# Turns of h by bank, a copy less before the aggregations, and a new order of steps in a four-layer graph kernel

## The chip, the cores and the metric

One core of one Trainium2 chip runs the whole kernel. The metric is device microseconds of one execution; a figure for a kernel is the median of several executions.

## What is computed

`x` is 32 x 256 x 512 in fp32, `adj` is 256 x 256. Four layers follow one another, each on `h = relu(layernorm(x))` and each added to `x`:

```
layer 0:  att = softmax(leaky(q[:,None,:] + k[:,:,None]));  x += relu(adj @ (h @ att^T) + bm)
layer 1:  z_l, z_g, v = h W_lang^T, h W_grav^T, h W_V^T
          K = gate * rownorm(relu(cos(z_l)) * adj_off) + (1 - gate) * rownorm(exp(-d2(z_g)/2s^2) * adj_off)
          x += (K v) W_O^T
layer 2:  x += adj^T-weighted h + bias     (W = adj * adj)
layer 3:  as layer 1 with its own weights
```

Layers 1 and 3 are the heavy ones. Products are made of fp16 pairs (a high part and a low part), three matmuls for one product.

## The kernel before

The 32 samples go in 16 pairs, and the two samples of a pair sit in two slots, `a` and `b`. Each slot has its own SBUF buffers (`xs_a`, `t_ln_a`, `hT_a`, ...) and four of the eight PSUM banks. While one slot is in one layer, the other is in another, so that the engines have work of both.

Every engine executes a list of steps that is written out by hand in the table `ORDER` (L33 to L143): for each engine a "head" (weights and the first pair), a "loop" (run 13 times) and a "tail". A name such as `b1G0` is a slot, a layer, a kind and a number; a small letter means the pair before the current one, a capital the current one. `run` (L451) looks each step up and emits it; steps wait for each other through semaphores alone. Each engine is strictly in order: a step that waits holds everything behind it on its engine.

The steps that matter here, with their functions:

- `BS` and `ST` on VectorE (DVE in the profile): `statistics` (L994, bn_stats of each row half `ct`) and `mean_and_variance` (L1006): a one-column copy `carry` (L1008), two bn_aggr (L1010), `var_in` (L1012). GpSimd (POOL) raises it to -1/2 (L1308), and `N`, `normalise` (L1015, L1023), makes `t_ln`, one tensor_scalar for each `ct`; each tells `t_done`.
- `T` on TensorE (PE): `turn` (L578) turns `t_ln` into two PSUM banks. The four blocks of row half 0 go first (two into each bank), then a wait for row half 1 and its four blocks. `T0` and `T1` on ScalarE (ACT) and on VectorE (L867, L1084) make the high and low fp16 part of `hT` out of bank 0 and bank 1. `G` and `L` (`project`, L588) multiply `hT` with W_grav and W_lang.
- `GG`, `GL` (`gram`, L620), `TG`, `TL` (`add_turned`), `RL` (`norm_rows`, L659), `V` (`values`, L666), `KT` (`turn_k`, L685), `Y` (`apply`, L693) finish layers 1 and 3; between `RL` and `KT` VectorE makes the mixed kernel (`RW`, `RL`, `BG`, `K`).
- `QA`, `AH`, `QK`, `AT`, `OT` are layer 0 on TensorE: q and k, `adj h`, the rows of q and k (L540, L542), the attention products (L557 to L561), and the turn of its result (`turn_out`, L573). `QK` waits for `ptl_done`, the low part of `adj h` that VectorE makes in `AH` (L1040).
- `S` is layer 2 (`support`, L708), and `add_2` (L1181, L1183) on VectorE adds it.
- `M` and `X` on the SyncE queue load weights and samples; `W..` steps of the head prepare the weights.

## Time and profile before

| | |
|---|---|
| median of 3 executions | 1963.32 us (1963.2 to 1964.47) |
| the profiled execution | 1963.62 us |
| its span, first to last instruction | 1961.9 us |
| TensorE busy | 1904.8 us (97% of the span) |
| VectorE busy | 1588.9 us (81%) |
| ScalarE busy | 961.4 us (49%) |
| granted TensorE clock, mean | 0.996 |

Times of rows are microseconds from the start of the span. A busy TensorE row means matmuls that follow one another without a gap; what it waits for stands in brackets. TensorE works nearly without a pause here, so time can come only from its waits, which are short and many.

### The profile page before, as it was taken

The numbers are of one execution on the slowest core, as the hardware profiler recorded it, in microseconds if no ns is written. First come the engines' busy times: TensorE is split into PE (matmuls) and PEld (weight loads), VectorE is DVE, ScalarE is ACT, GpSimd is POOL, SyncE is SP. The second block draws the span as 40 slices with busy tenths as digits, with TensorE's granted clock in tenths as the row PEclk, the third lists the DMA queues.
The fourth block names the chain that finished last, engine by engine and source line by source line (L and its number), as shares of the span: only waits on it lengthen the run. The fifth ranks groups of instructions, "written<-read, shape, count | busy, mean of one in ns | idle before, by whom it ended". The sixth has DMA issues, their size and how long they took to land.

```text
span 1961.9 us, 36621 instructions
## 1 busy us (share of the span) xinstructions
PE 1904.8 (97%) x14598; PEld 1405.6 (72%) x14598; DVE 1588.9 (81%) x4411; ACT 961.4 (49%) x1894; POOL 147.3 (8%) x206
## 2 busy tenths in 40 slices
...
DMA packets 23738, 44.82 MB, mean 23 GB/s; under 512 B 2704, under 2 KB 2960, under 8 KB 23568
## 3 DMA queue, kind: packets, MB, share of 16 engines
...
q14 instruction: 54, 0.44, 0.1%
...
## 4 chain that ended last, share of the span: by engine, by line
PE 74%; DVE 18%; ACT 3%; issue 2%; POOL 2%; POOLq 0%; DVEq 0%
PE bank_a L615 13%; PE bank_b L615 12%; PE bank_b L680 8%; PE bank_a L680 8%; PE bank_a L637 6%; PE bank_b L637 6%; PE bank_b L497 4%; DVE stats_a L1002 3%; PE bank_a L497 2%; PE bank_b L797 1%; PE bank_a L653 1%; PE bank_a L557 1%; PE bank_a L558 1%; PE bank_b L653 1%; DVE xs_b L1176 1%
## 5 line engine op out<-in xcount | busy, mean ns | idle before, releaser
L680 PE MATMUL bank_a<-w_vo_h,hT_a 128*128 128x512 f16 x512 | 168.0, 379 | 0.0
L680 PE MATMUL bank_b<-w_vo_h,hT_b 128*128 128x512 f16 x512 | 167.9, 379 | 0.0
L615 PE MATMUL bank_b<-hT_b,w_grav_h 128*128 128x256 f16 x704 | 127.0, 274 | 0.9 <-ACT hT_b L869 0.9
L615 PE MATMUL bank_a<-hT_a,w_lang_h 128*128 128x256 f16 x704 | 127.9, 273 | 0.0
L615 PE MATMUL bank_b<-hT_b,w_lang_h 128*128 128x256 f16 x704 | 126.1, 273 | 0.0
L615 PE MATMUL bank_a<-hT_a,w_grav_h 128*128 128x256 f16 x704 | 125.7, 272 | 0.0
L615 PE MATMUL bank_b<-hT_b,w_grav_l 128*128 128x256 f16 x448 | 104.5, 274 | 0.8 <-DVE hT_b L1086 0.8
L615 PE MATMUL bank_a<-hT_a,w_grav_l 128*128 128x256 f16 x448 | 103.5, 272 | 0.0
L615 PE MATMUL bank_b<-hT_b,w_lang_l 128*128 128x256 f16 x448 | 103.0, 273 | 0.0
L615 PE MATMUL bank_a<-hT_a,w_lang_l 128*128 128x256 f16 x448 | 103.0, 272 | 0.0
L680 PE MATMUL bank_a<-w_vo_l,hT_a 128*128 128x512 f16 x256 | 97.0, 379 | 0.0
L680 PE MATMUL bank_b<-w_vo_l,hT_b 128*128 128x512 f16 x256 | 97.0, 379 | 0.0
L680 PEld LDWEIGHTS bank_b<-w_vo_h,hT_b 128*128 128x128 f16 x512 | 50.1, 98 | 51.3
L680 PEld LDWEIGHTS bank_a<-w_vo_h,hT_a 128*128 128x128 f16 x512 | 50.1, 98 | 51.0
L875 ACT ACTIVATE zg_b<-bank_b 128x512 f16<-128x512 f32 x64 | 38.1, 596 | 97.9 <-PE bank_b L615 97.9
L497 PE MATMUL bank_b<-vh_b,zl_b 128*128 128x512 f16 x256 | 81.5, 380 | 2.8 <-DVE zg_b L1164 2.8
L497 PE MATMUL bank_a<-vh_a,zl_a 128*128 128x512 f16 x256 | 81.4, 379 | 0.1
L859 ACT ACTIVATE tmp_a<-bank_a,rs_a 128x256 f32<-128x256 f32 x32 | 13.4, 470 | 130.6 <-DVE rs_a L1069 130.6
L1093 DVE SCALAR_TENSOR_TENSOR zg_b<-bank_b,zg_b 128x512 f16<-128x512 f32 x64 | 42.7, 685 | 42.0 <-ACT zg_b L875 41.9
L615 PEld LDWEIGHTS bank_b<-hT_b,w_grav_h 128*128 128x128 f16 x704 | 69.2, 98 | 9.5 <-ACT hT_b L869 1.4
L1308 POOL TENSOR_TENSOR rstd_b<-var_in_b,minus_half 128x2 f32<-128x2 f32 x48 | 38.9, 810 | 494.5 <-DVE var_in_b L1012 494.5
L615 PEld LDWEIGHTS bank_b<-hT_b,w_lang_h 128*128 128x128 f16 x704 | 68.9, 98 | 8.0
...
## 6 DMA issues: line engine op xcount, KB each, us to landing
...
```

Of the source, the lines that this page charges most:

```text
L497: mm = pe.matmul(to, left(a, t), right(b, t), start=start and n == 0, stop=stop and n == len(sums) - 1, skip_group_check=shared)
L557: pe.matmul(bank[s][mt][:, 0:C + 1], left, PT[s][0][:, nt, 0:C + 1], start=nt == 0, stop=False)
L558: pe.matmul(bank[s][mt][:, 0:C], left, PT[s][1][:, nt, :], start=False, stop=False)
L615: mm = pe.matmul(to, block, hT[s][part][:, dt, :], start=part == 0 and e == 0 and n == 0, stop=part == 1 and n == DT - 1, skip_group_check ...
L637: mm = pe.matmul(to[:, nt * C:(nt + 1) * C], u[s][part][:, et, nt * P:(nt + 1) * P], hT[s][0][:, et, :], start=part == 0 and nt == 0 and e ...
L653: mm = pe.matmul(to[:, nt * C + mt * P:nt * C + (mt + 1) * P], half[s][:, mt, nt * P:(nt + 1) * P], ident[:], is_transpose=True, start=Fal ...
L680: mm = pe.matmul(bank[s][1 + half][:], hT[s][a][:, dt, half * P:(half + 1) * P], w[b][:, dt, :], start=dt == 0 and a == b, stop=dt == DT - ...
L797: mm = pe.matmul(tile_bank(job * DT + dt)[:], staging[job % 4][kt // 2][:, kt % 2, dt * P:(dt + 1) * P], wo_t[kt], start=kt == 0, stop=kt ...
L875: act.activation(z[s][0][:, 2 * half:2 * half + 2, :], bank[s][b0 + half][:], ACT.Copy, scale=1.0 / H_SCALE).then_inc(zh_done[s], 1)
L1002: a = dve.bn_stats(stats[s][:, f, ct, :], (xin if f else xs)[s][:, ct, :])
L1093: dve.scalar_tensor_tensor(z[s][1][:, 2 * half:2 * half + 2, :], bank[s][b0 + half][:], 1.0 / H_SCALE, z[s][0][:, 2 * half:2 * half + 2, : ...
L1308: pool.tensor_tensor(rstd[s][:, 0, :], var_in[s][:, 0, :], minus_half[:], ALU.pow).then_inc(rstd_done[s], 1)
```

## The change

Three edits. `turn` goes bank by bank: both row halves' two blocks of bank 0, then those of bank 1; the wait for row half 1 now stands behind two transposes instead of four, and each bank tells `hT_ps` when it is full. The copy `carry` in `mean_and_variance` is gone with its buffer. All lists of `ORDER` except the loads are rewritten; the steps are the same ones, except that the four last steps of the attention move across the seam between the parts (the loop of TensorE begins at `A0QA` and ends with `B0AT3`).

```diff
             def turn(s, j, layer, n):
 
-                for ct in range(CT):
-                    pe.wait_ge(t_done[s], t_done.at(j, 2 * (layer - 1) + ct + 1))
-                    for dt in range(DT):
-                        mm = pe.transpose(bank[s][dt // 2][:, (dt % 2) * C + ct * P:(dt % 2) * C + (ct + 1) * P],
-                                          t_ln[s][:, ct, dt * P:(dt + 1) * P], ident[:])
-                        if ct == CT - 1 and dt % 2 == 1:
-                            mm.then_inc(hT_ps[s], 1)
+                for b in range(2):
+                    for ct in range(CT):
+                        if b == 0:
+                            pe.wait_ge(t_done[s], t_done.at(j, 2 * (layer - 1) + ct + 1))
+                        for dt in (2 * b, 2 * b + 1):
+                            mm = pe.transpose(bank[s][b][:, (dt % 2) * C + ct * P:(dt % 2) * C + (ct + 1) * P],
+                                              t_ln[s][:, ct, dt * P:(dt + 1) * P], ident[:])
+                    mm.then_inc(hT_ps[s], 1)
...
             def mean_and_variance(s, j, layer, n):
                 f = int(layer == 0)
-                dve.tensor_copy(carry[s][:, f:f + 1], stats[s][:, f, 0, 0:1])
                 for ct in range(CT):
...
     "dve": { "head":
-            a0BS0 a0BS1 W0MX a0ST a0N W0SC W0SQ W0BP W0AD W1MX a0H0 a0H1 W1SC W0LO W2MX b0BS0 b0BS1 W2SC a0QM
+            a0BS0 a0BS1 a0ST a0N W0MX W0SC W0SQ W0BP W1MX W0AD W1SC a0H0 a0H1 W0LO W2MX W2SC a0QM a0AH0 a0AH1
...
     "pe": { "loop":
-            b1V2 b1V3 a3Y0 a3Y1 b1Y0 b1Y1 A0AT0 A0AT1 A0AT2 A0AT3 B0QA A0OT b2S B0AH0 B0AH1 A1T B0QK A1G0 A1G1
+            A0AT0 A0AT1 A0AT2 A0AT3 B0QA A0OT B0AH0 B0AH1 b2S A1T B0QK A1G0 A1G1 A1L0 b3T A1L1 b3G0 b3G1 b3L0
```

What the new lists do at three places, as the instructions stand in a row on an engine (the names are those above; `_a` and `_b` are the slots).

VectorE in the loop, from the low part of `adj h` of slot a (`A0AH`) to the normalising of slot a for layer 3 (`a3N`). Before:

```order
L1040 SCALAR_TENSOR_TENSOR PTl_a<-bank_a,PTh_a 128x512 x2
L1086 SCALAR_TENSOR_TENSOR hT_b<-bank_b,hT_b 128x512 x2
L1183 SCALAR_TENSOR_TENSOR xs_a<-bank_a,l_unscale,xs_a 128x512 x2
L1002 BN_STATS stats_b<-xin_b 128x6
L1002 BN_STATS stats_a<-xs_a 128x6 x2
L1008 COPY carry_a<-stats_a 128x1
L1010 BN_AGGR mv_a<-stats_a 128x2 x2
L1012 TENSOR_SCALAR var_in_a<-mv_a 128x2
L1050 TENSOR_REDUCE Q_a<-bank_a 128x1
```

and with the change:

```order
L1038 SCALAR_TENSOR_TENSOR PTl_a<-bank_a,PTh_a 128x512 x2
L1084 SCALAR_TENSOR_TENSOR hT_b<-bank_b,hT_b 128x512 x2
L1001 BN_STATS stats_b<-xin_b 128x6
L1048 TENSOR_REDUCE Q_a<-bank_a 128x1
L1049 TENSOR_SCALAR nQ_a<-Q_a 128x1
L1050 TENSOR_SCALAR qd_a<-qk_a,Q_a 128x4
L1091 SCALAR_TENSOR_TENSOR zg_b<-bank_b,zg_b 128x512
L1181 SCALAR_TENSOR_TENSOR xs_a<-bank_a,l_unscale,xs_a 128x512 x2
L1001 BN_STATS stats_a<-xs_a 128x6 x2
L1008 BN_AGGR mv_a<-stats_a 128x2 x2
L1010 TENSOR_SCALAR var_in_a<-mv_a 128x2
L1021 TENSOR_SCALAR t_ln_a<-xs_a,mv_a,rstd_a 128x512 x2
```

The maximum of q and one half of `zg_b` moved ahead of the statistics of slot a; before, they and the second statistics of `xin_b` stood between these and `t_ln_a`.

ScalarE in the loop, around the turned result of layer 0 of slot a (`r_a`, L864). Before:

```order
L859 ACTIVATE tmp_a<-bank_a,rs_a 128x256 x2
L816 ACTIVATE h_b<-t_ln_b 128x512 x2
L864 ACTIVATE r_a<-bank_a,bm_col,l_unscale 128x512
L825 ACTIVATE qk_b<-bank_b,qk_unscale 128x8
L864 ACTIVATE r_a<-bank_a,bm_col,l_unscale 128x512
```

and with the change:

```order
L815 ACTIVATE h_b<-t_ln_b 128x512 x2
L858 ACTIVATE tmp_a<-bank_a,rs_a 128x256 x2
L824 ACTIVATE qk_b<-bank_b,qk_unscale 128x8
L863 ACTIVATE r_a<-bank_a,bm_col,l_unscale 128x512 x2
L819 ACTIVATE PTh_b<-bank_b 128x2x256 x2
```

The high part of `h_b` and the copy of q and k now come before the two `r_a`, which stand together.

TensorE in the tail, from the last `gram` of slot a on. Before, slot a's chain up to its norm row (L662) went ahead of slot b's:

```order
L653 MATMUL bank_a<-ident,zl_a 128x128 x4
L662 MATMUL bank_a<-ident,rsl_a 128x128 x2
L637 MATMUL bank_b<-hT_b,zg_b 128x256 x16
L637 MATMUL bank_b<-hT_b,zl_b 128x256 x16
L653 MATMUL bank_b<-ident,zg_b 128x128 x4
L680 MATMUL bank_b<-w_vo_h,hT_b 128x512
L680 MATMUL bank_b<-w_vo_l,hT_b 128x512
L680 MATMUL bank_b<-w_vo_h,hT_b 128x512 x2
L680 MATMUL bank_b<-w_vo_l,hT_b 128x512
L680 MATMUL bank_b<-w_vo_h,hT_b 128x512
L653 MATMUL bank_b<-ident,zl_b 128x128 x4
L662 MATMUL bank_b<-ident,rsl_b 128x128 x2
```

and with the change:

```order
L636 MATMUL bank_a<-hT_a,zg_a 128x256 x16
L636 MATMUL bank_a<-hT_a,zl_a 128x256 x16
L636 MATMUL bank_b<-hT_b,zl_b 128x256 x16
L652 MATMUL bank_b<-ident,zg_b 128x128 x4
L679 MATMUL bank_b<-w_vo_h,hT_b 128x512
L679 MATMUL bank_b<-w_vo_l,hT_b 128x512
L679 MATMUL bank_b<-w_vo_h,hT_b 128x512 x2
L679 MATMUL bank_b<-w_vo_l,hT_b 128x512
L679 MATMUL bank_b<-w_vo_h,hT_b 128x512
L652 MATMUL bank_b<-ident,zl_b 128x128 x4
L661 MATMUL bank_b<-ident,rsl_b 128x128 x2
```

Slot a's turns, first values and norm row (`A3TG`, `A3V0`, `A3TL`, `A3RL`) went behind slot b's norm row and values; `A3V1` and `A3KT` went behind `B1Y1` and `B2S`.

## Rows read from the trace of the kernel before

**Rows 1.** The page, part 1, TensorE and the others.

```profile
PE 1904.8 (97%) x14598; PEld 1405.6 (72%) x14598; DVE 1588.9 (81%) x4411; ACT 961.4 (49%) x1894; POOL 147.3 (8%) x206
```

**Rows 2.** Who TensorE waited for, whole span: us in total, times, longest.

```profile
PE bank_b L540 <- DVE PTl_b L1040: 9.6, 15, 0.8
PE bank_a L540 <- DVE PTl_a L1040: 9.6, 15, 0.7
PE bank_b L573 <- DVE tmp_b L1074: 5.5, 16, 0.9
...
PE bank_a L573 <- DVE tmp_a L1074: 3.6, 15, 0.8
PE bank_b L557 <- ACT E_b L855: 3.1, 1, 3.1
```

**Rows 3.** Stretches: us, busy PE, PEld, DVE, ACT, POOL, clock, DMA, GB/s.

```profile
122.00:124.00 2.00, 2.00 (x8) 0.76 (x7) 2.00 (x5) 1.63 (x4) 0.41 (x1) 0.50 0.00 0
...
375.40:490.80 115.40, 113.61 (x896) 84.95 (x894) 96.66 (x269) 57.56 (x112) 9.01 (x12) 1.00 0.06 20
...
1920.00:1922.00 2.00, 2.00 (x6) 0.66 (x5) 0.00 (x0) 0.00 (x0) 0.00 (x0) 0.50 0.00 0
```

**Rows 4.** Timeline of PE in one round of the loop, first half.

```profile
1055.27 1.06 PE L573 MATMUL bank_b<-ident,tmp_b 128*128 128x128 f32 x8 [0.28 <-DVE tmp_b L1074]
...
1062.21 1.11 PE L583 MATMUL bank_b<-ident,t_ln_b 128*128 128x128 f32 x8
1063.96 0.29 PE L540 MATMUL bank_a<-ident,qm_a 128*128 128x128 f32 x1 [0.63 <-DVE PTl_a L1040]
...
1072.41 1.04 PE L583 MATMUL bank_a<-ident,t_ln_a 128*128 128x128 f32 x8
```

**Rows 5.** Timeline of DVE in the same half.

```profile
1059.93 0.15 DVE L1008 COPY carry_b<-stats_b 128x1 f32<-128x1 f32 x1
1060.00 0.24 DVE L1010 BATCH_NORM_AGGREGATE mv_b<-stats_b 128x2 f32<-128x6 f32 x2
...
1061.61 1.00 DVE L1023 TENSOR_SCALAR t_ln_b<-xs_b,mv_b,rstd_b 128x512 f32<-128x512 f32 x2 [0.52 <-POOL rstd_b L1308]
...
1070.53 1.28 DVE L1093 SCALAR_TENSOR_TENSOR zg_b<-bank_b,zg_b 128x512 f16<-128x512 f32 x2
1071.73 0.99 DVE L1023 TENSOR_SCALAR t_ln_a<-xs_a,mv_a,rstd_a 128x512 f32<-128x512 f32 x2
```

**Rows 6.** Groups of DVE instructions by line: count, busy, mean ns, idle before.

```profile
L1008 DVE COPY carry_a<-stats_a 128x1 f32<-128x1 f32 x64 | 9.8, 153 | 2.1
```

**Rows 7.** Timeline of ACT, second half of the round.

```profile
1114.08 0.78 ACT L864 ACTIVATE r_a<-bank_a,bm_col,l_unscale 128x512 f32<-128x512 f32 x1
1114.74 0.27 ACT L825 ACTIVATE qk_b<-bank_b,qk_unscale 128x8 f32<-128x8 f32 x1
1114.89 0.79 ACT L864 ACTIVATE r_a<-bank_a,bm_col,l_unscale 128x512 f32<-128x512 f32 x1
```

**Rows 8.** Timeline of DVE, second half of the round.

```profile
1114.96 1.45 DVE L1082 TENSOR_TENSOR xs_a<-r_a,xin_a 128x512 f32<-128x512 f32 x2
...
1118.95 1.00 DVE L1023 TENSOR_SCALAR t_ln_a<-xs_a,mv_a,rstd_a 128x512 f32<-128x512 f32 x2 [0.75 <-POOL rstd_a L1308]
```

**Rows 9.** Timeline of PE in the tail.

```profile
1901.80 0.43 PE L662 MATMUL bank_b<-ident,rsl_b 128*128 128x128 f32 x2
...
1906.15 0.83 PE L689 MATMUL bank_b<-ident,KK_b 128*128 128x128 f32 x4 [0.89 <-DVE KK_b L1158]
...
1919.10 0.61 PE L497 MATMUL bank_b<-h_b,adj_h 128*128 128x512 f16 x1 [3.67 <-ACT h_b L816]
```

**Rows 10.** The chain that ended last, a turn and a quarter of the values.

```profile
1839.40 1.29 PE bank_b L680 x6
1840.70 0.44 PE bank_b L653 x4
```

**Rows 11.** Timeline of PE in the head.

```profile
11.68 0.40 PE L751 MATMUL bank_b<-ident,abs_max 128*128 128x128 f32 x2 [0.84 <-DVE abs_max L1201]
...
29.87 0.68 PE L765 MATMUL bank_b<-t_ln_b 128*128 128x128 f32 x4 [0.89 <-ACT E_b L954]
```

**Rows 12.** Timeline of DVE in the head.

```profile
10.79 0.69 DVE L1199 TENSOR_REDUCE abs_max<-adj_sb 128x1 f32<-128x512 f32 x1
...
12.79 1.00 DVE L1023 TENSOR_SCALAR tmp_a<-xin_a,mv_a,rstd_a 128x512 f32<-128x512 f32 x2 [0.83 <-POOL rstd_a L1304]
```

More of the change, by code:

```diff
@@ L50 @@
             b1V1 a3Y0 a3Y1 b1KT b1V2 b1V3 A0AT0 b1Y0 b1Y1 B0QA A0AT1 A0AT2 A0AT3 A0OT B0AH0 B0AH1 b2S A1T B0QK
             A1G0 A1G1 A1L0 A1L1 b3T A1GG b3G0 b3G1 b3L0 b3L1 b3GG b3GL A1GL b3TG b3V0 b3TL b3RL A1TG A1V0 A1TL
-            A1RL A1V1 b3V1 b3KT b3V2 b3V3 A1KT A1V2 A1V3 b3Y0 b3Y1 A1Y0""",
+            A1RL A1V1 b3V1 b3KT b3V2 b3V3 A1KT A1V2 A1V3 b3Y0 b3Y1 A1Y0 A1Y1 B0AT0 B0AT1 B0AT2 B0AT3""",
         "loop": """
-            a1Y1 b0AT0 b0AT1 b0AT2 b0AT3 A0QA b0OT A0AH0 A0AH1 a2S b1T A0QK b1G0 b1G1 b1L0 b1L1 a3T b1GG a3G0
@@ L55 @@
-            a3G1 a3L0 a3L1 a3GG a3GL b1GL a3TG a3V0 a3TL a3RL b1TG b1V0 b1TL b1RL b1V1 a3V1 a3KT a3V2 a3V3 b1KT
-            b1V2 b1V3 a3Y0 a3Y1 b1Y0 b1Y1 A0AT0 A0AT1 A0AT2 A0AT3 B0QA A0OT b2S B0AH0 B0AH1 A1T B0QK A1G0 A1G1
-            A1L0 b3T A1L1 b3G0 b3G1 b3L0 b3L1 b3GG b3GL b3TG A1GG A1GL b3V0 b3TL b3RL A1TG A1V0 A1TL A1RL A1V1
-            b3V1 b3KT b3V2 b3V3 A1KT A1V2 A1V3 b3Y0 b3Y1 A1Y0""",
-        "tail": """
-            a1Y1 b0AT0 b0AT1 b0AT2 b0AT3 A0QA b0OT A0AH0 A0AH1 a2S b1T A0QK b1G0 b1G1 b1L0 b1L1 a3T b1GG a3G0
-            a3G1 a3L0 a3L1 a3GG a3GL b1GL a3TG a3V0 a3TL a3RL b1TG b1V0 b1TL b1RL b1V1 a3V1 a3KT a3V2 a3V3 b1KT
-            b1V2 b1V3 a3Y0 a3Y1 b1Y0 b1Y1 A0AT0 A0AT1 A0AT2 A0AT3 A0OT B0QA b2S B0AH0 A1T B0AH1 A1G0 A1G1 b3T
-            B0QK A1L0 A1L1 b3G0 b3G1 b3L0 b3L1 b3GG b3GL A1GG A1GL b3TG b3V0 b3TL b3RL A1TG A1V0 A1TL A1RL A1V1
-            b3V1 b3KT b3V2 b3V3 A1KT A1V2 A1V3 b3Y0 b3Y1 A1Y0 A1Y1 B0AT0 B0AT1 B0AT2 B0AT3 B0OT A2S B1T B1G0
-            B1G1 B1L0 A3T B1L1 A3G0 A3G1 A3L0 A3L1 A3GG A3GL A3TG A3V0 A3TL A3RL B1GG B1GL B1TG B1V0 B1TL B1RL
-            B1V1 A3V1 A3KT B1KT B1V2 B1V3 B1Y0 B1Y1 B2S A3V2 A3V3 B3T B3G0 B3G1 B3L0 B3L1 B3GG B3GL B3TG B3V0
-            B3TL B3RL A3Y0 B3V1 A3Y1 B3KT B3V2 B3V3 B3Y0 B3Y1""",
@@ new lines @@
+            A0QA b0OT A0AH0 A0AH1 a2S b1T A0QK b1G0 b1G1 b1L0 b1L1 a3T b1GG a3G0 a3G1 a3L0 a3L1 a3GG a3GL a3TG
+            b1GL a3V0 a3TL a3RL b1TG b1V0 b1TL b1RL b1V1 a3V1 a3KT a3V2 a3V3 b1KT b1V2 b1V3 a3Y0 a3Y1 b1Y0 b1Y1
+            A0AT0 A0AT1 A0AT2 A0AT3 B0QA A0OT B0AH0 B0AH1 b2S A1T B0QK A1G0 A1G1 A1L0 b3T A1L1 b3G0 b3G1 b3L0
+            b3L1 A1GG b3GG b3GL b3TG A1GL b3V0 b3TL b3RL A1TG A1V0 A1TL A1RL b3V1 A1V1 b3KT b3V2 b3V3 A1KT A1V2
+            A1V3 b3Y0 b3Y1 A1Y0 A1Y1 B0AT0 B0AT1 B0AT2 B0AT3""",
@@ new lines @@
+        "tail": """
+            A0QA b0OT A0AH0 A0AH1 a2S b1T A0QK b1G0 b1G1 b1L0 b1L1 a3T b1GG a3G0 a3G1 a3L0 a3L1 a3GG a3GL b1GL
+            a3TG a3V0 a3TL a3RL b1TG b1V0 b1TL b1RL a3V1 b1V1 a3KT a3V2 a3V3 b1KT b1V2 b1V3 a3Y0 a3Y1 b1Y0 b1Y1
+            A0AT0 A0AT1 A0AT2 A0AT3 A0OT b2S B0QA B0AH0 A1T B0AH1 A1G0 A1G1 b3T B0QK A1L0 A1L1 b3G0 b3G1 b3L0
+            A1GG b3L1 b3GG b3GL A1GL b3TG b3V0 b3TL b3RL A1TG A1V0 A1TL A1RL A1V1 b3V1 b3KT b3V2 b3V3 A1KT A1V2
+            A1V3 b3Y0 b3Y1 A1Y0 A1Y1 B0AT0 B0AT1 B0AT2 B0AT3 B0OT A2S B1T B1G0 B1G1 B1L0 A3T B1L1 B1GG A3G0 A3G1
+            A3L0 A3L1 A3GG A3GL B1GL B1TG B1V0 B1TL B1RL B1V1 A3TG A3V0 A3TL A3RL B1KT B1V2 B1V3 B1Y0 B1Y1 A3V1
+            B2S A3KT A3V2 A3V3 B3T B3G0 B3G1 B3L0 B3L1 B3GG B3GL B3TG B3V0 B3TL B3RL B3V1 A3Y0 A3Y1 B3KT B3V2
+            B3V3 B3Y0 B3Y1""",
```

124 lines of the change are left out of this document (61 added, 63 removed).

## The prediction

> **What bounds it now.** I read the page first: TensorE is busy 1904.8 us of a span of 1961.9 [rows 1], so no more than 57 us can be had without taking matmuls away, and the change takes none away. Next who TensorE waited for [rows 2]. Two steps of each round make half of its waits: the rows of q and k (L540), 0.64 us each, 30 times, 19.2 in all, and the turn of the attention's result (L573), 9.1 in all. Then the stretches: one round of the loop is 115.4 us, of which TensorE works 113.61 [rows 3]. The gap of 1.8 per round is the two L540 and the two L573 waits and nothing else. The loop is thus a full TensorE with four small holes; the rest of the 57 lies in the head and the tail, and there the granted clock also falls: 0.50, the level of 1.2 GHz, at 122 and at 1920 us [rows 3], both times behind a wait of over 3 us [rows 2, 9]. The timelines of one round then say what ends each hole. The L540 wait ends 0.15 after VectorE's second PTl, and that stands behind `t_ln`, which starts when GpSimd's rstd comes [rows 4, 5, 8]. So a hole shrinks by what the chain turned result, add, statistics, rstd, `t_ln`, PTl gets shorter, measured against TensorE's own clock.
>
> **The copy.** 128 copies of 0.153 us go [rows 6] (slot b has as many as slot a). The aggregation starts 0.07 behind the copy's start [rows 5], since small instructions overlap, so each is worth 0.07 where its chain is exposed and nothing elsewhere: VectorE is 81% busy and TensorE does not see it. Low end 0 (another wait covers it), high end 0.15 (its duration); I take 0.07, because the start of the aggregation is what the chain waits for. It is exposed once in front of each L540 and about three times in the tail; both are in the sums below.
> The Trainium skill (VectorE: DVE Perf Modes, "The DRAIN you can't avoid") says that a Vector instruction starts only when the pipe of the one before has emptied; by it each copy would cost its whole 0.15, and the sum below would be 2.6 us larger. The trace does not agree, by the 0.07.
>
> **The loop, first half** (slot b in layer 0's end, then layer 1). TensorE's list is the same up to L540. On VectorE the second h0 of slot a moves ahead of the statistics and the copy goes, which lets L1069 and L1074 start up to 0.12 earlier: the L573 hole of 0.28 [rows 4] becomes 0.16. The low part of the product `adj h` stays behind `t_ln_b`, so its hole keeps its shape, with 0.07 for the copy. L540 comes 0.12 + 0.07 = 0.19 earlier.
> Next is the turn for layer 3, `a3T`, at 1072.41, without a wait [rows 4]. `t_ln_a` stood at 1071.73 behind q's maximum, the second statistics of `xin_b` and both halves of `zg_b` (1.28 for the two) [rows 5]. Now only one half stands before it, but that one must wait for its matmuls; step by step (half a `zg_b` at 1066.7, the two adds and the statistics to 1070.2, aggregation, GpSimd) I get 1071.43. TensorE arrives at 1072.22. The eight transposes take 1.04 unhindered, 0.11 apart. The second row half of `t_ln_a` ends 1.00 after 1071.43 and needs 0.11 to be seen, at 1072.54; two transposes cover until 1072.44, four would have covered until 1072.66. So **the bank order costs 0.10 here**. At `b1T` it waits longer too, but in front of L540, which waits anyway; the work that hides it is PTl, and if PTl came earlier, up to 0.22 would show. The gain of the bank order, bank 0 full 0.22 earlier where both halves are ready, I cost at nothing: the projections of the loop wait for no `hT`, since L540 and other steps stand between. Net of this half: 0.09.
>
> **The loop, second half.** ScalarE's first `r_a` starts at 1114.08, right behind the two `h_b`, and q and k stand between the two `r_a`, so the second starts at 1114.89 [rows 7]; the adds at 1114.96 take 1.45 instead of 1.3 for it [rows 8]. In the new list `h_b` comes before the attention's `tmp_a` and q and k before both: first `r_a` at 1113.99, as soon as its bank is full, the second 0.66 behind it. Relative to TensorE, the statistics come 0.25 earlier, the copy gives 0.07, so `t_ln_a` of 1118.95 [rows 8] comes 0.32 earlier. Given back: one `add_2` (0.78 a piece) now stands between `t_ln_a` and the second PTl in place of the first PTl (0.60), 0.18 (if that add waits for `b2S`, which now runs behind `AH` on TensorE, it is more; I get its product 0.15 before it is asked for). The hole shrinks by about 0.15 to 0.2; I take 0.18. The cover of `b2S` is unchanged in length, the two steps only swap.
> A round gives 0.09 + 0.18 = 0.27. There are 13 rounds and the first part of the tail is one more: **14 x 0.27 = 3.8 us.** Ends: 0 (each list sets a new last arrival) and 25, all four holes gone.
>
> **The tail.** Before, slot b's norm row is at 1901.80 and its kernel's turn at 1906.15, with 0.89 of idle [rows 9]. What moves behind it, two turns of four matmuls (0.44 each), six products (1.29) [rows 10] and the two matmuls of the norm row (half a turn, 0.22), is 2.4 us, so slot b's chain starts 2.4 earlier, and these fill the time to its `KT`, with `B1V1` 3.7 of 4.35. Everything after `B1KT` hangs on slot b: two layer norms, layer 2, layer 3. Slot a's leftovers fill holes of 3.67 [rows 9] and after. Against it: VectorE's `A3BG` and `A3K` now sit between the two `B2H`, and the second waits for them, some 0.3. The copies give 0.2. Together **2.3 to 2.6, I take 2.5**; low end 0, high end 5 if the filler also keeps the clock up.
>
> **The head.** VectorE's list now has `a0ST a0N` before `W0MX`. The maximum of adj (at 10.79) comes after the normalising, which starts at 12.79 and takes 0.92 [rows 12]; with GpSimd free earlier, the maximum starts at about 12.95. The wait of 0.84 at 11.68 [rows 11] becomes 3.0: a loss of 2.2. The steps `W1SQ2` and `W1SQ3`, put later, let the 0.89 and another 0.3 go, so 1.1 stays. Before `b0AT0`, a hole of 3.1 [rows 2], the q maximum and the exponentials come 0.3 to 0.5 earlier. Net **loss 0.7**, between a gain of 2 and a loss of 3.
>
> **Sum:** 3.8 + 2.5 - 0.7 = 5.6 off the profiled execution's 1963.6, 1958.0; the median lies 0.3 below that execution, so **1957.8 us**. A measurement of this kernel can tell about 0.2%, 3.9 us, from no change.
>
> **Rivals.**
> (1) *The waits only move, and the clock takes the tail's gain.* The head's new hole of 3 us is as long as those after which the clock went to 0.50 [rows 2, 3]; a half-speed stretch like that at 122 costs about 2 us, and slot b's chain can also be met by VectorE's work for slot a. For it: each list was near a limit. Then the loop gives 2 and head and tail together cost 1 or nothing: 1962. The Trainium skill (TensorE: Matmul & The Clock Gate, "HAM oscillation — how this bites in real kernels") has the array fall to half clock after idle gaps between bursts; for the head that gives the same 1962, and the trace agrees so far as 122 and 1920 show it.
> (2) *Slower: the turn's second wait shows.* There are 64 turns in layers 1 and 3. If TensorE comes to each within 0.4 us of `t_ln`, the wait now stands 0.22 us nearer, and 64 x 0.22 = 14 us come on top: 1972. It decides as soon as the second half of `t_ln` arrives later than 0.22 behind TensorE. For it: `b1T` took 1.11, so was already touched, and `a3T` missed by nothing [rows 4]. Against: two of four turns stand before L540, and `b3T` has over half a microsecond.
> (3) *More gain.* The lists may remove most of the L540 holes, by an arrival that I took as fixed (the low part of `adj h` behind `t_ln`): half of 28 us goes, 1949.
> (4) *It does nothing* belongs to (1): a copy off the path, and equal lists otherwise.
>
> **Chances.** Forecast 0.58 (nearly all of it beyond 0.2%, 0.05 within), (1) and (4) 0.23, (2) 0.07, (3) 0.12. Faster 0.53 + 0.12 = 0.65; same 0.05 + 0.23 = 0.28; slower 0.07. The range runs from the forecast's end with a better tail and half of (3), 1951, to the upper end of (1), 1963.
>
> **What would show it.** L540 waits of about 0.6 in the first half and 0.45 in the second; L573 of slot b 0.16; the turn of `t_ln_a` for layer 3 about 1.15 long instead of 1.04; the head's L751 wait near 3 us; slot b's norm row 2.4 earlier against the end. I am wrong if the L540 waits are gone or larger, if L583 shows waits of its own, or if the head's wait drops the clock.

## The result and the profile after

| | before | after |
|---|---|---|
| median | 1963.41 us (1963.01 to 1964.79, 8 runs) | 1957.3 us (1956.53 to 1959.34, 8 runs) |
| the profiled execution | 1963.62 us | 1956.99 us |
| its span | 1961.9 us | 1955.2 us |
| TensorE busy | 1904.8 us | 1906.8 us |

The ratio is 0.9969, with a 95% interval of 0.9961 to 0.9978: the change takes off 6.1 us, or 0.3%. The forecast was 1957.8. The total is right within half a microsecond, but its terms are not, as the traces show.

The page of the changed kernel, part 1, the busy time and count of each engine, answers to [rows 1].

```profile
PE 1906.8 (98%) x14598; PEld 1406.2 (72%) x14598; DVE 1577.7 (81%) x4283; ACT 966.3 (49%) x1894; POOL 147.8 (8%) x206
```

VectorE has 128 instructions fewer, the copies. TensorE has the same number of matmuls and 2.0 us more of busy time. Next, who TensorE waited for in the changed kernel (us in total, times, longest), against [rows 2].

```profile
PE bank_b L538 <- DVE PTl_b L1038: 6.8, 14, 0.5
PE bank_a L538 <- DVE PTl_a L1038: 6.3, 15, 0.5
PE bank_b L571 <- DVE tmp_b L1072: 3.7, 16, 0.7
PE bank_b L495 <- ACT h_b L815: 3.6, 1, 3.6
PE bank_a L571 <- DVE tmp_a L1072: 3.5, 15, 0.8
...
PE bank_b L555 <- ACT E_b L854: 2.7, 1, 2.7
PE bank_b L750 <- DVE abs_max L1199: 2.4, 1, 2.4
```

The wait for `PTl` (L540 before, L538 now) fell from 19.2 to 13.1 us, and the wait for `tmp` from 9.1 to 7.2. These are 8 us, more than the whole change, and not the gain of the loop: a steady round got only 0.17 us shorter. Two rows of TensorE's timeline for one round, first half, say where the rest went; they answer to [rows 4].

```profile
1053.92 1.06 PE L571 MATMUL bank_b<-ident,tmp_b 128*128 128x128 f32 x8 [0.16 <-DVE tmp_b L1072]
...
1060.81 1.33 PE L583 MATMUL bank_b<-ident,t_ln_b 128*128 128x128 f32 x8
1062.55 0.29 PE L538 MATMUL bank_a<-ident,qm_a 128*128 128x128 f32 x1 [0.41 <-DVE PTl_a L1038]
...
1071.01 1.19 PE L583 MATMUL bank_a<-ident,t_ln_a 128*128 128x128 f32 x8
1072.03 1.91 PE L636 MATMUL bank_b<-hT_b,zg_b 128*128 128x256 f16 x16
```

The turn of slot b takes 1.33 where it took 1.11, and the wait behind it 0.41 where it was 0.63. From the start of the turn to L538 it is 1.74, and it was 1.75: what left the row of the wait stands in the row of the turn. A wait inside a group of matmuls that run close behind each other is shown in brackets nowhere; the group is longer instead. So from here on I compare **starts of steps**, not waits. Three marks cut the execution: the head, to the turn of slot b's first attention result; 15 rounds, to the same step of the last pair; the tail, to the end.

| | head | 15 rounds | tail | span |
|---|---|---|---|---|
| before | 131.7 | 1732.2 | 98.0 | 1961.9 |
| after | 131.8 | 1729.9 | 93.5 | 1955.2 |
| gained | -0.1 | 2.3 | 4.5 | 6.7 |

The tail gave two thirds. (The head ends, and the tail begins, at a mark and not where a list ends: the lists called "head" also cover the first of the 15 rounds, and the lists called "tail" the last.) Its rows on TensorE, against [rows 9]:

```profile
1896.56 0.43 PE L661 MATMUL bank_b<-ident,rsl_b 128*128 128x128 f32 x2
...
1900.90 0.83 PE L688 MATMUL bank_b<-ident,KK_b 128*128 128x128 f32 x4 [0.23 <-DVE KK_b L1156]
...
1913.79 0.61 PE L495 MATMUL bank_b<-h_b,adj_h 128*128 128x512 f16 x1 [3.56 <-ACT h_b L815]
...
1922.89 1.33 PE L583 MATMUL bank_b<-ident,t_ln_b 128*128 128x128 f32 x8 [1.33 <-DVE t_ln_b L1021]
```

The mark (L573, now L571) lies at 1863.9 before and at 1861.7 after. Slot b's norm row is 2.2 ahead there and 5.24 at L662/L661: 3.0 us come from the new order. Up to L583 it is 5.5 (L583 stood at 1928.39 with a wait of 1.79), and at the end 6.65. The last 1.1 lie behind that turn, where the clock differs. Stretches of both kernels, of before first: us, busy time of each engine, granted clock, DMA. 1930 to 1935 before and 1924 to 1929 after begin at nearly the same step.

```profile
1930.00:1935.00 5.00, 4.76 (x29) 3.36 (x30) 1.94 (x3) 1.01 (x2) 0.00 (x0) 0.66 0.01 3
```

```profile
1914.00:1919.00 5.00, 4.83 (x17) 1.89 (x16) 3.48 (x11) 1.92 (x5) 0.00 (x0) 0.69 0.00 0
...
1924.00:1929.00 5.00, 4.17 (x38) 3.34 (x36) 1.98 (x3) 1.50 (x3) 0.00 (x0) 1.00 0.02 3
```

A third stretch at the level of 1.2 GHz is gone; the two others, behind the holes of about 3 us that end at 120 and at 1914, are still there. The second of them is shorter, though: the clock was at 0.50 for 6.8 us from 1916.7 before, and for 3.4 us from 1913.7 after. What that is worth comes out of the run `after_old_head` below.

### The profile page after: what moved, and what is told of

It reads as the page before. It is cut to its first block, busy times and chain, and to the rows that moved or that the text cites. A ratio compares the mean times of both kernels' runs of the same rounds, so it can differ in the third digit from the quotient of the medians.

```text
span 1955.2 us, 36476 instructions
## 1 busy us (share of the span) xinstructions
PE 1906.8 (98%) x14598; PEld 1406.2 (72%) x14598; DVE 1577.7 (81%) x4283; ACT 966.3 (49%) x1894; POOL 147.8 (8%) x206
## 4 chain that ended last, share of the span: by engine, by line
PE 76%; DVE 18%; issue 2%; POOL 2%; ACT 1%; DMA 0%; DVEq 0%; SPq 0%; POOLq 0%
PE bank_a L614 13%; PE bank_b L614 12%; PE bank_a L679 8%; PE bank_b L679 8%; PE bank_a L636 6%; PE bank_b L636 6%; PE bank_b L495 4%; DVE stats_a L1001 3%; PE bank_a L495 3%; PE bank_b L764 2%; PE bank_b L796 1%; PE bank_a L652 1%; PE bank_a L555 1%; PE bank_a L556 1%; PE bank_b L652 1%
## 5 line engine op out<-in xcount | busy, mean ns | idle before, releaser
L815 ACT ACTIVATE h_b<-t_ln_b 128x512 f16<-128x512 f32 x32 | 18.5, 622 | 131.1 <-DVE t_ln_b L1021 131.1
L1021 DVE TENSOR_SCALAR t_ln_b<-xs_b,mv_b,rstd_b 128x512 f32<-128x512 f32 x96 | 48.2, 544 | 34.6 <-POOL rstd_b L1306 34.5
```

Source lines behind the costliest of these rows:

```text
L1021: dve.tensor_scalar((t_ln0 if f else t_ln)[s][:, ct, :], (xin if f else xs)[s][:, ct, :], mv[s][:, f, ct, 0:1], rstd[s][:, f, ct:ct + 1], ...
```

## The experiments

Each ran beside the kernel before on one chip, but not all on the same chip; the kernel before took 1963.19 to 1963.76 us there, so medians of two rows compare to about half a microsecond. The parts of the span come from the profiled execution; "round" is a steady round of the loop, from one turn of slot b's result to the next, and the three steps beside it are times between starts: the turn of slot a for layer 3, the turn of slot a for layer 1 up to the rows of q and k, and from there to the next turn (slot a's first projections, 50 matmuls).

| kernel | median us | head | 15 rounds | tail | round | a3 turn | a1 turn | a1 project |
|---|---|---|---|---|---|---|---|---|
| before | 1963.41 | 131.7 | 1732.2 | 98.0 | 115.47 | 0.87 | 1.67 | 5.92 |
| before_bank_turn | 1966.78 | 131.9 | 1735.4 | 98.2 | 115.70 | 1.08 | 1.67 | 5.90 |
| before_no_copy | 1960.1 | 133.0 | 1729.1 | 96.8 | 115.29 | 0.87 | 1.67 | 5.92 |
| both_edits_old_lists | 1961.47 | 131.9 | 1730.1 | 96.9 | 115.33 | 0.96 | 1.67 | 5.90 |
| after | 1957.3 | 131.8 | 1729.9 | 93.5 | 115.30 | 1.02 | 1.54 | 5.89 |
| after_row_turn | 1959.5 | 133.4 | 1730.1 | 94.3 | 115.30 | 0.88 | 1.54 | 6.05 |
| after_with_copy | 1962.96 | 131.8 | 1734.1 | 94.4 | 115.60 | 1.08 | 1.61 | 5.89 |
| after_a3_row | 1956.7 | 131.7 | 1727.8 | 93.8 | 115.13 | 0.88 | 1.54 | 5.89 |
| after_old_tail | 1961.31 | 133.1 | 1729.9 | 96.8 | 115.28 | 1.01 | 1.54 | 5.90 |
| after_old_head | 1958.71 | 131.7 | 1731.0 | 94.1 | 115.30 | 1.02 | 1.53 | 5.89 |
| after_filled | 1956.6 | 131.5 | 1729.7 | 93.5 | 115.28 | 1.01 | 1.54 | 5.89 |
| ah_early | 1956.3 | 134.1 | 1727.9 | 94.3 | 115.15 | 0.88 | 1.54 | 5.90 |
| ah_early_filled | 1954.79 | 131.3 | 1728.0 | 93.7 | 115.14 | 0.87 | 1.54 | 5.89 |
| low_part_covered | 1946.35 | 131.6 | 1719.4 | 94.6 | 114.52 | 0.87 | 1.54 | 5.89 |

### The bank order alone, put in and taken out

```diff
--- before
+++ before_bank_turn
-                for ct in range(CT):
-                    pe.wait_ge(t_done[s], t_done.at(j, 2 * (layer - 1) + ct + 1))
-                    for dt in range(DT):
+                for b in range(2):
+                    for ct in range(CT):
+                        if b == 0:
+                            pe.wait_ge(t_done[s], t_done.at(j, 2 * (layer - 1) + ct + 1))
+                        for dt in (2 * b, 2 * b + 1):
...
```

> The kernel before with nothing changed but the order of the transposes: bank by bank. Theory (the bank order costs where TensorE comes close behind t_ln and gives nothing in the loop): TensorE reached the turn for layer 3 of slot a at 1072.41, t_ln_a had started at 1071.73, so its second half ends at 1072.73 and two transposes cover only until 1072.63: with the time to be seen, 0.15 to 0.2 us per round, 14 times 0.17 = 2.4 us; in the tail the projections start 0.22 earlier twice, 0.4 back. About 2 us slower, 1965.4. Rival (bank 0 is full earlier, and that is part of the gain of the change): 1 us faster or more. The other three turns of a round keep their length or lie in front of the wait for the low part of adj h.

Measured: 1966.78 us, a ratio of 1.0016 (1.0007 to 1.0025), 3.2 us slower. The turn for layer 3 of slot a went from 0.87 to 1.08 in every round, and 15 rounds take 3.2 us more. The theory holds, with the cost at 0.21 instead of 0.17, which is the time of two transposes (0.11 each).

> The changed kernel with the old order of the transposes, row half by row half. Theory: the turn for layer 3 of slot a goes from 1.02 (start to the next step's start) to the 0.87 of before, since four transposes cover the second half of t_ln_a, 14 times 0.15 = 2.1 us; twice in the tail the projection waits 0.22 longer, 0.4. About 1.7 us faster than the changed kernel, 1955.6. Rival (the bank order is part of the gain): 1 us slower or more, above 1958. The third stretch at the lower clock, near 1924, which the change removed, stays away if the order of the lists removed it, and is back if the bank order did.

Measured: 1959.5 us, ratio 0.9978 (0.9968 to 0.9988): not faster than the changed kernel. The theory is wrong; the rival's number (above 1958) came, and only a part of it by the rival's reason. The turn of slot a did shrink, 1.02 to 0.88, and the round stayed at 115.30. What took the 0.15 stands in the second half, rows of TensorE's timeline of this kernel, then of the changed one at the same place (`_h` and `_l` in the input are the parts of the weight; the second matmul of the group x2 is the first that needs the low part of `hT_a`):

```profile
1352.43 0.60 PE L540 MATMUL bank_b<-ident,qk_b 128*128 128x128 f32 x4
...
1353.31 0.27 PE L613 MATMUL bank_a<-hT_a,w_grav_h 128*128 128x256 f16 x1
1353.42 0.54 PE L613 MATMUL bank_a<-hT_a,w_grav_l 128*128 128x256 f16 x2
1353.79 0.60 PE L613 MATMUL bank_a<-hT_a,w_grav_h 128*128 128x256 f16 x4
```

```profile
1350.71 0.60 PE L540 MATMUL bank_b<-ident,qk_b 128*128 128x128 f32 x4
...
1351.58 0.27 PE L614 MATMUL bank_a<-hT_a,w_grav_h 128*128 128x256 f16 x1
1351.69 0.38 PE L614 MATMUL bank_a<-hT_a,w_grav_l 128*128 128x256 f16 x2
1351.91 0.60 PE L614 MATMUL bank_a<-hT_a,w_grav_h 128*128 128x256 f16 x4
```

The pair of matmuls takes 0.54 instead of 0.38: between them TensorE waits for that low part, which VectorE makes after ScalarE has made the high one out of a full bank. With the bank order bank 0 is full 0.22 earlier. With the old lists it is nearly not there (5.92), because TensorE comes to it 0.13 later, through the longer turn (1.67). So the bank order costs 0.15 at one turn of the round and gives 0.16 at another, and **it gives that only with the new lists**. In its profiled execution what this run is above the changed kernel is not in the rounds; it is in the head (1.6) and the tail (0.8), where the lower clock held for 6.8 us each time instead of 3.4 (below). The third stretch stayed away, so it is not the bank order that removes it.

### One turn by row, the rest by bank

```diff
             def turn(s, j, layer, n):
+                if s == 0 and layer == 3:
+                    for ct in range(CT):
+                        pe.wait_ge(t_done[s], t_done.at(j, 2 * (layer - 1) + ct + 1))
+                        for dt in range(DT):
...
+                    return
```

> The changed kernel with the old row order in one of its four turns alone, that of slot a for layer 3. From the rounds of the runs so far: with the new lists the bank order costs 0.15 in this turn (1.02 against 0.87) and gives 0.16 in the second half (from the rows of q and k to the next turn 5.89 against 6.05, where the projections wait for hT of slot a). Theory: the two are separate, so the round comes to 115.15 instead of 115.30, 14 times 0.15 = 2.1 us: 1955.2. Rival: what is saved in this turn comes back at the next wait of the round (the first for hT_a or for the attention's exponentials), and the round stays at 115.30: 1957.3.

Measured: the round is 115.13, as the theory says, and 15 rounds take 2.1 us less. The median of 5 runs, 1956.7 (1954.67 to 1958.89), is only 0.6 under that of the changed kernel; runs of one kernel differ by 4 us here, so the gain in the total stays unsettled, and the one in the rounds is shown.

### The copy alone, taken out and put back

```diff
--- before
+++ before_no_copy
             def mean_and_variance(s, j, layer, n):
                 f = int(layer == 0)
-                dve.tensor_copy(carry[s][:, f:f + 1], stats[s][:, f, 0, 0:1])
```

> The kernel before with nothing changed but the one-column copy left out. Theory (the copy costs 0.07 where its chain is exposed, the distance between its start and that of the aggregation): the two waits for PTl go from 0.63 to 0.56 each, 0.14 per round, 14 times, and 0.2 to 0.3 in the tail: 2.2 us faster, 1961.2. Rival A (its whole duration of 0.15 counts): 4.5 us faster, 1958.9. Rival B (another arrival covers it): nothing, 1963.4.

> The changed kernel with the one-column copy put back. Theory (0.07 where exposed): three places of a round now (the turn of the result of layer 0 in slot b, and the two waits for PTl), 0.14 to 0.21 per round and 0.3 in the tail: 2.3 to 3.2 us slower, 1959.6 to 1960.5. Rival A (its duration of 0.15): 4.5 to 6 slower. Rival B (covered): nothing.

Measured: without it the kernel before takes 1960.1, ratio 0.9981 (0.9972 to 0.999), 3.5 us faster; with it the changed kernel takes 1962.96, ratio to before 0.9998 (0.9989 to 1.0006), 5.7 us slower than without. Of this the 15 rounds hold 3.1 and 4.2 us in the profiled executions. The tail holds 1.2 of the first, nearly all of it the third stretch at the lower clock, which is gone there, and 0.9 of the second, of which some 0.6 is again the length of a stretch (below). The price of one copy is not higher than I thought, but lower, and it is paid more often. VectorE's timeline, `after_with_copy` first, then the changed kernel:

```profile
1059.91 1.28 DVE L1002 BATCH_NORM_STATS2 stats_b<-xs_b 128x6 f32<-128x512 f32 x2
1061.22 0.15 DVE L1008 COPY carry_b<-stats_b 128x1 f32<-128x1 f32 x1
1061.29 0.24 DVE L1010 BATCH_NORM_AGGREGATE mv_b<-stats_b 128x2 f32<-128x6 f32 x2
1061.57 0.17 DVE L1012 TENSOR_SCALAR var_in_b<-mv_b 128x2 f32<-128x2 f32 x1
```

```profile
1057.26 1.28 DVE L1001 BATCH_NORM_STATS2 stats_b<-xs_b 128x6 f32<-128x512 f32 x2
1058.58 0.25 DVE L1008 BATCH_NORM_AGGREGATE mv_b<-stats_b 128x2 f32<-128x6 f32 x2
1058.86 0.17 DVE L1010 TENSOR_SCALAR var_in_b<-mv_b 128x2 f32<-128x2 f32 x1
```

From the statistics to `var_in` it is 1.66 with the copy and 1.60 without: 0.06 for one. The rounds say how many are exposed. Between `after_with_copy` and the changed kernel the step before the turn of slot b's result falls by 0.11 (6.29 to 6.18), the one from it to `b1T` by 0.06, the a3 turn by 0.06, the a1 turn by 0.07: 0.30, five copies of 0.06. The first of these holds two, `A0ST` and `a2ST`, which both stand on VectorE in an unbroken row before the reciprocals that `tmp_b` needs. With the old lists only three of the five show (0.18), since the a3 and a1 turns waited for others. The new lists thus raised what the copy is worth.

### Both edits with the old lists, and old pieces in the new lists

> Bank order and no copy, with all lists of before. Theory (sum of parts): the round of the old lists is 115.47, minus 0.18 for the copy, plus 0.23 for the bank order: 115.52, and the tail 97: 1964.0, no better than before, so the lists are what makes the bank order bearable. Rival (the bank order pays where t_ln comes earlier, as it does without the copy): 115.3 and 1960.5.

Measured: 1961.47, ratio 0.9988 (0.9979 to 0.9997). The round is 115.33, which is the rival's number (115.3), but not by its reason: the bank order does not pay here, it only costs less. In the old lists it cost 0.23 with the copy and costs 0.04 without it; the a3 turn is 0.96 instead of 1.08, since two copies (`a3ST` and `B0ST`) stood in front of `t_ln_a` in the old list, 0.12 together. About 2 us of the 6 are thus there without any new list, and the lists bring about 4 more.

The tail alone, on all engines; TensorE's lines:

```diff
--- after
+++ after_old_tail
     "pe": { "tail":
-            A3L0 A3L1 A3GG A3GL B1GL B1TG B1V0 B1TL B1RL B1V1 A3TG A3V0 A3TL A3RL B1KT B1V2 B1V3 B1Y0 B1Y1 A3V1
+            ... B1G1 B1L0 A3T B1L1 A3G0 A3G1 A3L0
+            A3L1 A3GG A3GL A3TG A3V0 A3TL A3RL B1GG B1GL B1TG B1V0 B1TL B1RL ...
...
```

> The changed kernel with the tail lists of before. Theory (slot b's chain starts 2.4 us earlier because slot a's turns, values and norm row went behind it, and the waits around it are hidden, 3.0 in all, and with it goes the third stretch at the lower clock): from the turn of slot b's last result (1861.7) to the end it takes 93.5 in the changed kernel, 96.8 in the old lists without the copy; so about 96.9 here, 3.3 us slower, 1960.6. Rival (the tail's gain is the copy's and the clock's, by chance): 94 to 94.5 and 1958.

Measured: 1961.31, ratio 0.9989 (0.998 to 0.9998), the tail 96.8 us. The theory's 96.9 came: 3.3 us more in the tail, and 4.0 more in the median. Of the 3.3 some 0.6 is not the order of steps but the length of the stretch at 1914, 6.8 us in this profiled execution and 3.4 in that of the changed kernel (next run), which leaves 2.6 to 2.7 for the lists. There was no third stretch at the lower clock in this run either, nor in `before_no_copy` and `both_edits_old_lists` (96.8 and 96.9), while `before` and `before_bank_turn` have it (98.0 and 98.2). It costs 1.1: from the turn of slot b for layer 3 to the end it is 33.5 us with it and 32.4 without. Among these five profiled executions the old tail has it only with the copy; that is no proof that the copy brings it.

> The changed kernel with the head lists of before. The prediction gave the new head a loss of 0.7. Theory from the traces: both heads reach the turn of slot b's first result at 131.7 to 131.9, since VectorE and ScalarE end the hole at 120 in both; what the new head loses at its wait at 11 us (2.4 against 0.8) it wins at two waits at 28 to 30 us (1.2): no difference, 1957.3, up to the chance of a short or long stretch at the lower clock (1.6 us between them). Rival (the new head is worse, as predicted): 0.7 faster, 1956.6.

Measured: 1958.71 (1958.24 to 1959.54, 10 runs), ratio 0.9977 (0.9968 to 0.9986), which overlaps that of the changed kernel. The head is 131.7 us, to a tenth that of both others: the forecast loss of 0.7 is not there. But the head's lists also cover the first round, and there the new ones gain: it takes 115.10 here and 114.68 in the changed kernel. So the new head's lists are not a loss of 0.7 but a gain of 0.3 (0.1 lost up to the mark, 0.4 won behind it). The rest of what this run's profiled execution is longer has three parts. Three rounds took 0.35 longer than the steady 115.3, where the changed kernel has three that took 0.13 to 0.26 longer, and the last round took 0.24 more; why, the runs don't show. The tail is 94.2 instead of 93.6 (span less marks), with the same lists: both reach the first product with `h_b` 52.1 us behind the mark, and the turn for layer 3 behind it at 61.8 here and at 61.2 in the changed kernel. Between the two stands the stretch at 0.50, 6.8 us long here and 3.4 there. **A long stretch in the tail costs 0.6.**

### Work put into the holes

```diff
+                    for k in range(18 if s == 1 and j == 0 else 0):
+                        pe.transpose(bank[s][0][:, 0:P], ident[:], ident[:])
                 pe.wait_ge(eh_done[s], eh_done.at(j, nt + 1))
...
+                for k in range(14 if s == 1 and j == PAIRS - 1 else 0):
+                    pe.matmul(bank[s][0][:], pick3[:], bias3[:], start=True, stop=True)
                 for mt in range(CT):
                     pe.matmul(bank[s][mt][:], pick3[:], bias3[:], start=True, stop=False)
```

> The changed kernel with work put into two holes of TensorE: 18 transposes whose result is written over, in front of slot b's first attention product (the hole of 2.70 at 117 us), and 14 more products of bias and pick, also written over, in front of slot b's last layer 2 (the hole of 3.56 at 1910 to 1914). Theory (the lower clock follows the holes): no stretch at 0.50 after them, slot b's last layer 2 takes 2.6 instead of 4.6 us, the tail is 2.0 shorter; in the head the attention products at 119.7 to 123.5 run at full clock and 1 to 1.7 us come back: 1954 in all, and the spread of the runs gets smaller, since the length of these stretches is what differs from run to run (3.5 to 7 us). Rival A: the chain of VectorE and ScalarE ends these waits anyway, and the clock costs nothing: 1957.3. Rival B: the fillers delay what stands behind them: slower.

Measured: 1956.6 (1956.23 to 1958.12, 5 runs). In the profiled execution the clock is 1.00 throughout, and yet head and tail are 131.5 and 93.5, where they were 131.8 and 93.5. Stretches in the head, of the changed kernel, of `after_row_turn` and of `after_filled`:

```profile
121.00:123.00 2.00, 1.14 (x5) 0.73 (x6) 2.00 (x5) 1.26 (x3) 0.75 (x1) 0.68 0.00 0
123.00:125.00 2.00, 2.00 (x6) 0.59 (x5) 2.00 (x4) 2.00 (x4) 0.00 (x0) 0.50 0.00 0
125.00:127.00 2.00, 2.00 (x11) 0.86 (x9) 1.86 (x4) 1.32 (x3) 0.00 (x0) 0.97 0.00 0
```

```profile
123.00:125.00 2.00, 1.78 (x6) 0.64 (x6) 2.00 (x5) 2.00 (x5) 0.00 (x0) 0.50 0.00 0
125.00:127.00 2.00, 2.00 (x7) 0.66 (x5) 1.97 (x4) 1.70 (x3) 0.00 (x0) 0.50 0.00 0
```

```profile
123.00:125.00 2.00, 1.34 (x7) 0.60 (x7) 2.00 (x5) 2.00 (x5) 0.00 (x0) 1.00 0.00 0
125.00:127.00 2.00, 2.00 (x14) 1.02 (x12) 2.00 (x4) 1.56 (x3) 0.00 (x0) 1.00 0.00 0
```

The stretch at 0.50 lasts 3.4 us in one kernel's profiled execution and 6.8 in another's, with the same steps. A short one costs 0.3 us in the head (131.8 against 131.5) and nothing in the tail, since TensorE at full clock only waits for VectorE and ScalarE instead; the long ones ended the head at 133.0 to 133.4, 1.3 to 1.6 us later than the short ones. Rival A is right for the short stretch, and an execution that has only short ones gains 0.3 us at most from the fillers.

### Taking the wait for PTl away

```diff
--- after_a3_row
+++ ah_early
     "dve": { "loop", "tail"
-            ... b1N A0AH0 A0AH1 ...
+            ... A0AH0 b1N A0AH1 ...
```

> The kernel after_a3_row (the changed one with the row order in slot a's turn for layer 3), and on VectorE one step moved: the first half of PTl_a (0.6 us) goes ahead of the normalising of slot b for layer 1, into the 0.58 us in which VectorE waits for GpSimd's rstd, in the loop and the tail. Theory (the wait for PTl ends when VectorE's second PTl does, and t_ln only stands before it): the second PTl comes 0.6 earlier, the wait of 0.41 before the rows of q and k is gone and the turn ends it; behind it the low part of hT_b becomes the limit (VectorE, 62.3 in the round in which the low products start at 62.6 now), so 0.25 of the 0.54 comes through: the round 114.9 instead of 115.13, 14 times 0.25 = 3.5 us, 1953.2. Rival A: all of it, 114.6 and 7.6 us, 1949. Rival B: t_ln_b is pushed back by the PTl in front of it and the turn behind it too: 115.13 or more, 1956.7 or slower.

> ah_early with the two fillers of after_filled. Theory: the round of ah_early, head and tail of after_filled (131.5 and 93.5 to 93.8), the granted clock at 1.00 throughout, the highest run nearer to the median: 0.5 us under ah_early. Rival: the fillers are worth nothing beside it.

Measured: `ah_early` 1956.3 (1956.14 to 1957.99, 5 runs), `ah_early_filled` 1954.79 (1954.61 to 1956.12). The round is 115.15 against 115.13: nothing, the number of rival B but not its mechanism, for the turn of slot b comes no later (6.89 us behind L571 with and without the move). The wait that was the largest of the whole kernel is gone from these rows of `ah_early_filled`, and another, of nearly the same size, stands two steps further:

```profile
1059.31 1.33 PE L594 MATMUL bank_b<-ident,t_ln_b 128*128 128x128 f32 x8
1060.48 0.28 PE L538 MATMUL bank_a<-ident,qm_a 128*128 128x128 f32 x1
...
1062.31 0.27 PE L625 MATMUL bank_b<-hT_b,w_grav_l 128*128 128x256 f16 x1 [0.46 <-DVE hT_b L1097]
```

From the turn's start to L538 it was 1.74 and is 1.17; from L538 to the next turn it was 8.45 and is 9.03. `PTl` and the low part of `hT_b` come from VectorE one behind the other, and both hang on `t_ln_b`.

`ah_early` has a head of 134.1, though its head lists are those of the changed kernel. It was 2 us late already at the turn of slot a's first result (76.5 against 74.5), and the trace says why: here the clock did fall behind the head's new hole. TensorE waited 2.76 us for the maximum of `adj` (2.37 in the changed kernel, 2.62 in `ah_early_filled`), and from 15.0 on it ran at 0.50 for 3.4 us, where the two others stayed at 1.00.

```profile
13.85 0.40 PE L759 MATMUL bank_b<-ident,abs_max 128*128 128x128 f32 x2 [2.76 <-DVE abs_max L1208]
```

```profile
15.00:18.00 3.00, 3.00 (x6) 1.58 (x5) 2.55 (x10) 0.00 (x0) 0.00 (x0) 0.50 0.96 359
```

### Work in front of the low products

```diff
--- ah_early_filled
+++ low_part_covered
+                        pieces = [(half, 0), (half, 1)]
+                        if split and part == 0:
+                            pieces = [(0, 0), (0, 1), (1, 0)] if half == 0 else [(1, 1)]
-                        for e in (0, 1):
+                        for hf, e in pieces:
...
     "dve": { "loop"
-            ... A0Q b1G0 a2S0 a2S1 ...
+            ... A0Q a2S0 b1G0 a2S1 ...
```

> ah_early_filled, and in slot b's projections for layer 1 the first third of the second half's high products (6 matmuls, 0.66 us) goes ahead of the first half's low ones, so that TensorE has work while VectorE makes the low part of hT_b; on VectorE the first addition of slot a's layer 2 goes ahead of slot b's first half of zg, into 0.73 us in which VectorE waits for ScalarE. Theory (what ends each hole of the first half is the chain t_ln, turn, high part, low part of hT, not PTl, so only work put in front of the low products can win): the wait of 0.46 for hT_b is covered, t_ln_a comes 0.6 earlier and its turn waits for nothing, the round is 114.7 instead of 115.14, 13 to 14 times 0.44 = 6 us: 1948.8 against 1954.8. Rival (it is handed on again, to the turn for layer 3 or the grams of slot b, as in ah_early): 115.1 and 1954.5.

Measured: **1946.35 us** (1946.15 to 1947.62, 5 runs), ratio 0.9914 (0.9901 to 0.9928): 16.8 us under the kernel before on that chip and 8.4 under `ah_early_filled`. The round is 114.52, 0.62 shorter, at one place: from L538 to the next turn 8.41 instead of 9.03. The same rows of this kernel, to the turn for layer 3, which waits for nothing:

```profile
1055.20 1.33 PE L594 MATMUL bank_b<-ident,t_ln_b 128*128 128x128 f32 x8
1056.37 0.27 PE L538 MATMUL bank_a<-ident,qm_a 128*128 128x128 f32 x1
...
1064.78 1.04 PE L584 MATMUL bank_a<-ident,t_ln_a 128*128 128x128 f32 x8
```

The wait had been shown as 0.46 and was worth 0.62 between starts: these matmuls take 0.27 each and start 0.11 apart, so one overlaps the next by 0.16, and 0.46 + 0.16 is the 0.62. I expected 0.44 because I counted the wait without the overlap. The run has two edits, which did not run apart. The rows say that the moved addition was needed too: slot a's `t_ln_a` started 8.28 us behind L538 in `ah_early_filled` and starts 7.59 behind it here, and by an estimate from these rows (its first half takes 0.5) it would otherwise have come after the turn's new place, 8.41. With both the holes of the first half are closed, and what is left of the loop's waits is in the second half (0.50 at L538) and at the two turns of the result.

## Why the prediction was right, and where it was not

**What bounds the kernel**: right. TensorE is full, the gain is in its short waits, and no resource changed.

**The copy**: mis-sized. The step that failed is "it is exposed once in front of each L540". One costs 0.06 (I took 0.07, the distance between two starts), but five of a round's eight are exposed, two of them in front of L573: 0.30 a round in the changed kernel, against the 0.14 in my sum. The rule of the Trainium skill that I weighed (VectorE: DVE Perf Modes, "The DRAIN you can't avoid") would make one copy 0.15. I read it too widely: the same section says that a next instruction that is not held starts earlier. The 0.06 of these rows agree with that, and with 0.15 they don't.

**The first half of the loop**: I gave the fall of the wait for `tmp_b`, 0.28 to 0.16, to the moved `h0` step and to the copy together. `before_no_copy` has the 0.16 with the old list: it is the copy's. The bank order's cost at `a3T` was forecast as 0.10 and is 0.15. Net I had 0.09; the starts give 0.12 + 0.06 - 0.15 = 0.03. The wait at L540 itself was shown as 0.41 in the changed kernel and not as the "about 0.6" that I had named as a sign: the longer turn took the difference, as said above, and the step from the turn to L538 kept its 1.74.

**The second half**: I forecast 0.18 and 0.13 came, as the a1 turn went from 1.67 to 1.54. My own terms, 0.32 less 0.18, give 0.14, and I took 0.18 without a reason; counted from the turn of slot a's result, `t_ln_a` comes 0.27 earlier and the second PTl 0.13. A step that failed, though it did not move this number, is "the projections of the loop wait for no `hT`", by which I costed the gain of the bank order at nothing. They did not in the trace of before. Once the lists let TensorE arrive 0.13 earlier, they would have, and the bank order's 0.16 is what kept them from it. A wait of zero in a trace says nothing about how near it is.

In sum a steady round gave 0.17 and not 0.27, and 15 rounds 2.3 where I had 3.8 for 14. The first of them gave 0.5, most of it by the head's lists, and three slower ones took some 0.6 back.

**The tail**: the mechanism is right, and so is nearly the size; the clock gave the rest of the 4.5, which I had at 2.5. The norm row of slot b comes 3.0 earlier, where I counted the 2.4 us of matmuls that moved behind it; the other 0.6 are, as far as the rows show, waits for slot a's own small steps, which now pass under slot b's (from the turn of `zl_a` to the norm row 0.70 before and 0.43 now). Further on 0.3 of it is lost again, as much as I had put on `A3BG` and `A3K`: with a long stretch on both sides the turn for layer 3 comes 2.7 earlier (64.5 behind the mark before, 61.8 in `after_old_head`). 0.6 more came because the stretch at 1914 was a short one in the profiled execution, which is luck, and 1.1 with the third stretch, which I had left at "the high end".

**The head**: I forecast a loss of 0.7 and found 0.1. The wait for the maximum of `adj` did grow, to 2.37 (I said 3.0), and the granted clock stayed at 1.00. But by the first mark at 74.5 us both kernels are level, and the hole at 120 ends with VectorE and ScalarE in both. What I left out is that the head's lists go on through the first round, and there they gain 0.4 (`after_old_head`).

**The rivals**: (1), that the clock would fall in the head's new hole, did not come in the profiled execution of the changed kernel, where the hole is 2.37, but it came in that of `ah_early` with the same head lists and 2.76, and with the longer wait it cost about the 2 us that I had put on it. In how many executions of the changed kernel it comes, the runs don't show. The rule of the Trainium skill beside it (TensorE: Matmul & The Clock Gate, "HAM oscillation — how this bites in real kernels") fits the stretches behind the holes at 120 and 1914 us and this one, not the 2.37 and 2.62 us at 11. (2), the turn's second wait, is real but small: 3.2 us in `before_bank_turn`, one turn of four, and not 14. (3), that most of the L540 holes could go, needed more than a list: `ah_early` took one away and gained nothing.

So the sum came out right to half a microsecond by luck, by terms that went wrong both ways: the loop 1.5 too high, the tail 2.0 too low (1.7 of it the clock), the head up to the mark 0.6 too pessimistic. Together they gave 1.1 more than I had forecast for the profiled execution, and the median took half of that back: it lies 0.3 above the profiled execution's 1956.99, where I had put it 0.3 below.
